# Mask loads ahead of adjacency loads, more row minima in PSUM, and a narrower wait of GpSimd in a two-layer graph kernel

**Profile.** The page is one execution under the profiler, slowest core; times in us unless marked ns, Lnnn a source line. Parts: engine busy times, 40 slices in busy tenths (PEclk is TensorE's granted clock), DMA queues, the critical chain, the costliest instruction groups (busy, mean ns, idle before and its releaser), DMA issues. The chain is left out here.

```text
span 866.3 us, 10947 instructions
## 1 busy us (share of the span) xinstructions
PE 771.0 (89%) x3334; PEld 520.4 (60%) x3334; DVE 661.2 (76%) x871; ACT 597.4 (69%) x892; POOL 378.0 (44%) x413
## 2 busy tenths in 40 slices
PE   5999999999999797999999999697584697869994
PEld 4788888888888685767777754343232243334441
DVE  5999999988756665485987797478999998685732
ACT  5788888868787575766777678455454665758764
POOL 1000000006555454576778697111446546369730
PEclk9999999999999998999999999899896998999997
DMA  8999999997898686898989659756879999789992
GB/s 334 416 415 414 417 416 417 415 359 242 265 311 274 231 281 218 271 316 299 309 305 323 230 149 305 204 145 188 238 222 247 262 266 290 202 231 284 286 284 79
DMA packets 100228, 246.05 MB, mean 284 GB/s; under 512 B 5810, under 2 KB 59220, under 8 KB 83796
## 3 DMA queue, kind: packets, MB, share of 16 engines
q1 hardware_dynamic: 90624, 178.28, 57.2%
q0 software_dynamic: 9216, 67.11, 28.5%
q10 hardware_dynamic: 340, 0.08, 0.0%
HBM read 174.15 MB, written 20.97 MB: 225 GB/s over the span
## 5 line engine op out<-in xcount | busy, mean ns | idle before, releaser
L479 POOL TENSOR_SCALAR turned<-adjT_high 128x512 f32<-128x512 f32 x112 | 81.1, 724 | 288.5 <-ACT adjT_high L901 284.2
L980 DVE TENSOR_TENSOR adjT_low<-ps,adjT_high 128x512 fp32r<-128x512 f32 x184 | 125.1, 687 | 71.1 <-ACT adjT_high L901 70.4
L980 DVE TENSOR_TENSOR split_low<-work,split_high 128x1024 fp32r<-128x1024 f32 x128 | 156.2, 1225 | 17.5 <-ACT split_high L791 6.4
L692 PEld LDWEIGHTS ps<-ident,work 128*128 128x128 f32 x1024 | 127.9, 142 | 55.2 <-issue 33.5
L791 ACT ACTIVATE split_high<-work 128x1024 fp32r<-128x1024 f32 x128 | 135.4, 1061 | 34.9 <-PE ps L554 27.0
L901 ACT ACTIVATE adjT_high<-ps 128x512 fp32r<-128x512 f32 x184 | 109.2, 598 | 68.1 <-PE ps L692 66.7
L692 PE MATMUL ps<-ident,work 128*128 128x128 f32 x1024 | 154.4, 274 | 0.0
L723 PE MATMUL ps<-work,values 128*128 128x512 f32 x256 | 125.0, 640 | 18.1 <-ACT work L881 13.1
L723 PE MATMUL ps<-late_rows,values 128*128 128x512 f32 x256 | 118.8, 616 | 17.7 <-ACT late_rows L881 17.7
L482 POOL TENSOR_SCALAR mask<-turned 128x512 int8<-128x512 f32 x128 | 109.0, 852 | 10.6
L554 PE MATMUL ps<-split_high,adjT_high 128*128 128x512 f32 x256 | 100.5, 393 | 11.3 <-DVE split_low L980 11.3
(11 more groups left out here) (114 smaller groups left out, 1180.3 us busy)
## 6 DMA issues: line engine op xcount, KB each, us to landing
work<-in_adj SPq DMA_DIRECT2D x64, 1024.0 KB, 11.4
work<-in_adj SPq DMA_DIRECT2D x32, 2048.0 KB, 8.2
work<-mask_dram POOLq DMA_DIRECT2D x32, 1024.0 KB, 7.1
late_rows<-mask_dram POOLq DMA_DIRECT2D x32, 1024.0 KB, 7.5
mask_dram<-mask SPq DMA_DIRECT2D x64, 256.0 KB, 6.5
pens<-mask_dram SPq DMA_DIRECT2D x27, 256.0 KB, 6.4
turned_pens<-mask_dram SPq DMA_DIRECT2D x27, 256.0 KB, 5.6
nearest_pens<-mask_dram SPq DMA_DIRECT2D x10, 256.0 KB, 2.8
```

Source lines behind the costliest of these rows:

```text
L479: nc.gpsimd.tensor_scalar(clipped, turned_part(g, k), TINY, 0.0, ALU.min, ALU.max)\
L692: mm = nc.tensor.transpose(ps[:, k % 4, u * P:(u + 1) * P], work[:, s, c:c + P], ident[:, :])
L980: return nc.vector.tensor_tensor(low, whole, high.bitcast(fp32), ALU.subtract)
```

**Old kernel.**

- measured, median of 3: 866.45 us (864.31 to 869.04)
- the profiled execution: 868.02 us, span 866.3 us
- busy: TensorE, VectorE, ScalarE, GpSimd: 771.0, 661.2, 597.4, 378.0 us
- TensorE busy, 240 to 290 and 290 to 340 us: 45.61 and 44.32 of 50 us, granted clock 0.97 and 0.93
- TensorE busy, 600 to 650 and 650 to 700 us: 34.64 and 31.82 of 50 us, granted clock 0.90 and 0.80
- VectorE busy, the same two stretches: 46.39 and 48.70 of 50 us
- DMA engines' busy share, by 50 us from 600 to 800, then 800 to 866: 0.83, 0.93, 0.92, 0.88, 0.80
- last wait of the chain that ended last: 17.77 us from 830.98, a mask addition's DMA

**Computes.**

```python
x_spec = einsum('nk,nc->kc', adj, x)                  # layer 0: a spectral filter
f      = einsum('nk,kc->nc', adj, exp(-evals*t)[:,None] * x_spec)
x = layernorm(x + f)
Wh = x @ W                                            # layer 1: graph attention
e  = leaky_relu((Wh @ a[:128])[:,None] + (Wh @ a[128:])[None,:], 0.2)
e  = where((adj > 0) | eye, e, -9e15)
x  = layernorm(x + softmax(e, axis=1) @ Wh)
```

**Change tried.** Pairs of masks are read ahead of a slot's adjacency piece and mask write, the first two during group 1 and three more during group 3; every such load waits for its own batch of masks. GpSimd waits, before a chunk's mask additions, for the masks up to this chunk's groups and no longer for all of them at chunk 0. Folds of chunk 2 from pair 5 on accumulate in PSUM, as chunk 3's did; four tasks of chunk 3 go from the loop of chunk 1 to that of chunk 2. In the last chunk's loop no `finish_attention` stands between the lifts: those of chunk 2 come after it. ScalarE's early `bend` of a tile, its work on the last group's rows, and TensorE's turning of the minima are placed at other tiles.

```diff
@@ -91,7 +91,7 @@
     }
     FIRST_TASKS = chunk_tasks(0, range(12, 16))
     NEXT_TASKS = chunk_tasks(1, range(12, 16))
-    LATE_TASKS = {1: chunk_tasks(2, range(5, 16)) + chunk_tasks(3, range(5)), 2: chunk_tasks(3, range(5, 16))}
+    LATE_TASKS = {1: chunk_tasks(2, range(5, 16)) + chunk_tasks(3, range(1)), 2: chunk_tasks(3, range(1, 16))}
     TASKS = [task for g in range(2, GROUPS) for task in BACK_TASKS[g]]         + FIRST_TASKS + NEXT_TASKS + LATE_TASKS[1] + LATE_TASKS[2]
     FOLD_STEPS = {
         2: (10, 14, 18, 22),
@@ -354,15 +354,10 @@
                                  mask[:, batch % MASKS, :].rearrange("p (j i n) -> p j i n", i=2, n=GW)[:, :, i, :])\
                         .then_inc(mask_out[batch % MASKS], 16)
 
-            def masks_written(g):
-                for b in range(MASKS):
-                    sp.wait_ge(mask_out[b], (g + 1) * SLOTS // MASKS * 32)
-
             def load_pens(n):
                 c, j = TASKS[n]
                 batch = (2 * c + 1) * SLOTS + j // (KP // 2)
-                if n < IN_BACK:
-                    sp.wait_ge(mask_out[batch % MASKS], (batch // MASKS + 1) * 32)
+                sp.wait_ge(mask_out[batch % MASKS], (batch // MASKS + 1) * 32)
                 if user_before(n) is not None:
                     sp.wait_ge(nearest_taken, 2 * (user_before(n) + 1))
                 elif pen_place(n) in (2, 3, 4):
@@ -382,9 +377,10 @@
             load_x(0)
 
             PENS_LOADED = {
-                2: (2, 0, 0, 0),
-                3: (2, 0, 0, 2),
-                4: (3, 2, 2, 3),
+                1: (0, 0, 0, 2),
+                2: (0, 0, 0, 2),
+                3: (0, 0, 0, 5),
+                4: (0, 2, 2, 3),
                 5: (0, 2, 2, 1),
                 6: (2, 1, 1, 2),
                 7: (2, 2, 1, 0),
@@ -393,19 +389,17 @@
             for g in range(GROUPS):
                 for s in range(SLOTS):
                     sp.wait_ge(adjT_psum, g * TILES + (s + 1) * KP)
+                    for _ in range(PENS_LOADED.get(g, (0,) * SLOTS)[s]):
+                        load_pens(n)
+                        n += 1
                     if g + 1 < GROUPS:
                         load_piece(g + 1, s)
                     write_mask(g, s)
-                    for _ in range(PENS_LOADED.get(g, (0,) * SLOTS)[s]):
-                        load_pens(n)
-                        n += 1
                     if s == 1 and g > 0:
                         sp.wait_ge(x1_ready, g)
                         sp.dma_start(rows_of_group(x1_dram, g - 1), x1_rows[:, (g - 1) % 2, :, :])\
                             .then_inc(x1_out[(g - 1) % 2], 16)
                         load_x(g)
-            masks_written(GROUPS - 1)
-
             def load_many_pens(count):
                 for task in range(n, n + count):
                     load_pens(task)
@@ -429,18 +423,17 @@
                 sp.wait_ge(x1_out[i], 16 * GROUPS // 2)
             load_x1(0)
             n = load_many_pens(IN_NEXT - n)
-            n = load_many_pens(10)
+            n = load_many_pens(6)
             load_x1(1)
-            n = load_many_pens(4)
+            n = load_many_pens(6)
             write_rows(0)
             load_x1(2)
-            n = load_many_pens(4)
+            n = load_many_pens(3)
             write_rows(1)
             load_x1(3)
-            n = load_many_pens(8)
+            n = load_many_pens(len(TASKS) - n)
             write_rows(2)
             load_x1(4)
-            n = load_many_pens(len(TASKS) - n)
             write_rows(3)
             load_x1(5)
             for i in range(4, GROUPS):
@@ -524,8 +517,8 @@
                     if g == GROUPS - 1 and k in EARLY_ADDS:
                         masks_written(1)
                         add_mask(0, EARLY_ADDS.index(k))
-            masks_written(GROUPS - 1)
             for c in range(CHUNKS):
+                masks_written(2 * c + 1)
                 for j in range(len(EARLY_ADDS) if c == 0 else 0, PAIRS):
                     if c > 0:
                         for t in range(0 if j == 0 else 2 * j + 2, min(2 * j + 4, TILES)):
@@ -758,10 +751,10 @@
                             turn_attended(2 * c - 2)
                         if t == 9:
                             turn_attended(2 * c - 1)
-                        if t == 16 and c + 1 < CHUNKS:
+                        if t == 18 and c + 1 < CHUNKS:
                             pe.wait_ge(rows_taken, 2 * c)
                             turn_nearest(c + 1, c + 2)
-                        if t == 20 and c + 1 < CHUNKS:
+                        if t == 22 and c + 1 < CHUNKS:
                             spread_least(c + 2)
             turn_attended(GROUPS - 2)
             turn_attended(GROUPS - 1)
@@ -886,6 +879,10 @@
                 act.wait_ge(probs_used, (c - 1) * TILES + t + 1)
                 nc.scalar.activation(score_tile(t), slope_src[:, c * CHUNK:(c + 1) * CHUNK], ACT.Relu,
                                      bias=steep_dst[:, t:t + 1]).then_inc(bent, 1)
+
+            def bent_after(c, t):
+
+                return max((c - 1) * TILES + t + 4, 13 + t // 3)
 
             EARLY_PROBS = (20, 22, 25, 27, 29, 31)
             for g in range(GROUPS):
@@ -920,12 +917,12 @@
                 for t in range(len(EARLY_PROBS) if c == 0 else 0, TILES):
                     exponent(c, t)
                     if c == 0:
-                        if t == 9:
+                        if t == 7:
                             centre(GROUPS - 1)
                             scale_rows(GROUPS - 1)
-                        if t == 10:
+                        if t == 8:
                             copy_x1T(GROUPS - 1)
-                        if t == 11:
+                        if t == 9:
                             keep_src(GROUPS - 1)
                             keep_values(GROUPS - 1)
                         if t == 24:
@@ -939,9 +936,10 @@
                             for b in range(2):
                                 kept = nc.scalar.activation(first_sum[:, b, :], ps[:, b, :], ACT.Copy)
                             kept.then_inc(first_sum_made, 1)
-                    for early in POOL_TILES:
-                        if c + 1 < CHUNKS and t == (max(early + 2, 13 + early // 3) if c == 0 else early + 2):
-                            bend(c + 1, early)
+                    for n in range(1, CHUNKS):
+                        for early in POOL_TILES:
+                            if c * TILES + t == bent_after(n, early):
+                                bend(n, early)
                     if c > 0:
                         if t == 2 and c > 1:
                             copy_attended(2 * c - 2)
@@ -1121,14 +1119,19 @@
                 dve.wait_ge(dst_ready, j // 2 + 1)
                 dve.wait_ge(nearest_set, 1)
                 dve.wait_ge(nearest_taken, 2 * n + i)
+                if n == IN_NEXT and i == 0:
+                    dve.wait_ge(sumT_ready, GROUPS + 2)
                 pen, here = pen_places[pen_place(n)][:, i, :], minus_dst[:, 2 * j + i:2 * j + i + 1]
                 rows = nearest[:, c * CHUNK:(c + 1) * CHUNK]
-                if c < JOINED:
+                if n < IN_NEXT:
                     taken = nc.vector.scalar_tensor_tensor(rows, pen, here, rows, ALU.add, ALU.min)
                 elif j == 0 and i == 0:
                     taken = nc.vector.tensor_scalar(ps[:, 2:4, :], halves(pen), here, None, ALU.add)
                 elif j == PAIRS - 1 and i == 1:
                     taken = nc.vector.scalar_tensor_tensor(halves(rows), halves(pen), here, ps[:, 2:4, :],
+                                                           ALU.add, ALU.min)
+                elif n == IN_NEXT and i == 0:
+                    taken = nc.vector.scalar_tensor_tensor(ps[:, 2:4, :], halves(pen), here, halves(rows),
                                                            ALU.add, ALU.min)
                 else:
                     taken = nc.vector.scalar_tensor_tensor(ps[:, 2:4, :], halves(pen), here, ps[:, 2:4, :],
@@ -1235,17 +1238,18 @@
             nc.vector.tensor_tensor(first_sum, first_sum, first_shift, ALU.mult).then_inc(factor_used, 1)
             make_shift(1, 2)
 
-            LATE_STEPS = {1: tuple(range(0, 32, 2)), 2: tuple(range(0, 22, 2))}
+            LATE_STEPS = {1: (7, 8, 10, 11, 13, 14, 16, 17, 19, 21, 22, 24),
+                          2: (0, 1, 3, 4, 6, 7, 9, 10, 12, 13, 15, 16, 18, 19, 21)}
             for c in range(1, CHUNKS):
                 finish = iter(())
                 for t in range(TILES):
                     if t not in POOL_TILES:
                         lift(c, t)
-                    if c == 1 and t == 8:
+                    if c == 1 and t == 6:
                         join_sums()
-                    if t == 14:
+                    if t == 14 and c < JOINED:
                         finish = finish_attention(2 * c - 2)
-                    if t == 20:
+                    if t == 20 and c < JOINED:
```

(2 more changed lines are left out.)

**Effect.** Change in run time: -2.9%.

The changed kernel took 841.17 us (median of 3 runs, 840.75 to 841.83) against 866.45 us. The ratio is 0.9707, with a 95% interval from 0.9664 to 0.9751: 25.3 us less. The profiled execution's span went from 866.3 to 839.0 us.

The account below looks back on a forecast made before the run. TensorE paces the second pass, where VectorE can stall it; DMA engines are 80 to 93% busy in the attention stage. Mask stalls 9 + GpSimd's wait 5 + attention stage 8 = 22 us off 866.45: about 845 us, range 831 to 859.

Parts of the forecast that it names:

- GpSimd's wait for all masks: Turn to the attention stage: GpSimd stands 7.4 us ahead of a mask addition; about 5 us should reach the end.
- The stalls on masks: Second pass: folds wait for masks, TensorE stood 12.3 us for VectorE's low parts; earlier loads should save 9 us.
- Lead or place in the queue: Second pass: loads before the adjacency pieces and, for groups 2 and 3, a group earlier, together 9 us.
- the sum of 8 us: Attention stage: long wait removed, folds into PSUM, four pairs moved; 8 us credited, not 30, DMA engines being busy.
- VectorE's long wait of 25.6 us for the turned sums: Attention stage: one of VectorE's waits, 43.3 us in all; finishing chunk 2's rows after chunk 3's lifts removes it.
- the prediction's own warning: Attention stage: mask additions only queue earlier behind the same transfers; part of the case for about 870 us.
- The folds: Attention stage: a fold costs 1482 ns into SBUF, 1284 ns into PSUM; 22 folds move, 4.4 us.
- The strongest way to the other side: VectorE 10 us late for chunk 3's shift, additions queued, pieces delayed: about 870 us; chance of slower 0.05.

**Why the prediction was right, and which of its terms were off.**

The prediction was 845 us, range 831 to 859, and 841.17 us were measured. The main cause of the gain is the end of the stalls, two of them long, in the second pass over the adjacency matrix, where VectorE, in order, waited for mask loads and so stopped TensorE. With the new place and time of these loads alone the kernel took 851.8 us against 865.86 us, 14.1 of the 25.3 us. The rest is two smaller parts. With chunk 2's folds alone put back to SBUF the changed kernel took 849.37 us, 8.2 us more; with GpSimd's wait for all masks alone put back it took 844.82 us, about 3 us more by the ratios to the kernel before, 3.7 by the medians. These three add up to the 25 us. The other parts of the change together gave nothing that shows; only one of them, the later finish of chunk 2's rows, was tried by itself.

The time came out inside the range partly by luck: of the three terms of the sum the first was 5 us too small, the second about 2 too large, and the third was right in total although one of the gains it counted on was not there and the other was twice as large.

- **The stalls on masks: right place, sized too low (9 us forecast, 14 measured).** The forecast took TensorE's idle time of 12.3 us down to 9 because some stalls would be covered by queued matmuls. But idle time of TensorE itself is what is left after such cover; there was nothing to take off. And something was to be added: after idle times of 4.39 and 5.68 us the granted clock was 0.68 and 0.50 for about 5 us each, another 4.1 us of lost work by estimate. 12.3 + 4.1 = 16.4 us; the pass ended 15.7 us earlier in the changed kernel, and 14.8 us earlier with the loads alone, where TensorE still waited 1.4 us.
- **Lead or place in the queue: the prediction took the two as one step, and either is nearly enough.** Loading the masks in earlier groups alone gave 852.6 us, and putting the loads ahead of the adjacency piece and the mask write alone gave 849.19 us, against 865.86 us before.
- **GpSimd's wait for all masks: right place, sized too high (5 us forecast, about 3 measured).** GpSimd stood 7.4 us ahead of a mask addition of chunk 0 until all masks were written. Without this wait chunk 0 was 4 us shorter (72.2 us from the last group's turned sum to chunk 1's shift, 76.1 before, and 76.2 with the wait alone put back). The rest of the 7.4 us did not reach the end: in the changed kernel GpSimd stands 6.9 us for a lift of VectorE soon after.
- **The attention stage: the sum of 8 us was right by luck, its parts were not.** By the traces chunks 1 to 3 gave 12.8 - 6.5 + 1.4 = 7.7 us. The forecast counted on VectorE's long wait of 25.6 us for the turned sums, to be removed by finishing chunk 2's rows after chunk 3's lifts. This step failed, since that wait was never there. It stood at the end of the kernel, behind the last lift, where VectorE has nothing to do until TensorE has finished chunk 3, and in the changed kernel it is 35.0 us long. VectorE's timeline of the kernel before shows it, and the one that the change did remove:

```profile
806.31 0.18 DVE L1174 RECIPROCAL one_over_sum<-ps 128x4 f32<-128x4 f32 x1 [14.89 <-PE ps L603]
...
823.46 6.04 DVE L1079 SCALAR_TENSOR_TENSOR late_rows<-slope_src,slope_dst,ps 128x1024 f32<-128x1024 f32 x5
855.11 0.18 DVE L1174 RECIPROCAL one_over_sum<-ps 128x4 f32<-128x4 f32 x1 [25.61 <-PE ps L603]
```

- **Why the removed wait of 14.89 us gave nothing.** With chunk 2's rows finished between chunk 3's lifts again, and a wait of 11.46 us there, the changed kernel took 841.56 us against 841.17. From the first issue of chunk 3's 16 mask additions to the last landing the traces have 783.4 to 848.8 us before and 757.4 to 821.5 us after: 65.4 and 64.1 us, about 4 us for each of them. That is the prediction's own warning, that additions only queue earlier behind the same transfers, and in this chunk it came true. VectorE's lifts of that chunk ended at 829.5 us before and at 778.6 us after, 50 and 25 us behind the chunk's shift, and the end did not come nearer to the shift by more than 1.4 us. The last addition took 17.77 us before and 23.44 us after.
- **The folds: right direction, sized too low (4.4 us forecast, 8.2 measured).** The forecast took the difference of two means, 1482 ns in SBUF and 1284 ns in PSUM, times 22. But that mean of 35 folds includes those taken while GpSimd lifts nothing, which last 1.28 us in SBUF as well. The folds that move run beside GpSimd's lifts: with them in SBUF a pair took 4.73 us with a lift beside it and 2.69 us without. In the kernel before the 22 folds that ran in chunk 1 took 17.5 + 15.0 + 10.6 = 43.1 us (three groups below, 610 to 702 us), against 22 x 1.287 = 28.3 in PSUM, and VectorE was busy for 89.66 of the chunk's 92 us. The Trainium skill, page "SBUF — State Buffer", section "Who interferes with whom", says that a VectorE instruction with two inputs in SBUF contends with a GpSimd instruction that reads SBUF, and one with at most one such input (outside the two-port modes) does not. The traces agree: in the kernel before, the fold into SBUF reads mask and minima there and takes up to 3.5 us (shortest, median and longest of 44: 1250, 1284 and 3548 ns), and in the changed kernel none of 50 folds that read the minima from PSUM takes over 1.292 us. The one fold there that reads the minima from SBUF and only writes them to PSUM took 6.09 us, beside two lifts: here it counts where the input lies.

```profile
L1127 DVE SCALAR_TENSOR_TENSOR nearest<-turned_pens,minus_dst,nearest 128x1024 f32<-128x1024 int8 x8 | 17.5, 2188 | 0.5
L1127 DVE SCALAR_TENSOR_TENSOR nearest<-pens,minus_dst,nearest 128x1024 f32<-128x1024 int8 x8 | 15.0, 1877 | 0.5
L1127 DVE SCALAR_TENSOR_TENSOR nearest<-nearest_pens,minus_dst,nearest 128x1024 f32<-128x1024 int8 x6 | 10.6, 1770 | 0.4
```

- **The strongest way to the other side came in part.** It was that chunk 2, with 30 folds instead of 22, would make VectorE late for chunk 3's shift by 10 us, and that earlier mask loads would delay the adjacency pieces. Chunk 2 did take 84.0 us instead of 77.5. But right ahead of the shift it was VectorE that waited for TensorE's spread of the minima, which the change has put two tiles later, 10.34 us against 2.55 before:

```profile
750.75 1.42 DVE L1091 SCALAR_TENSOR_TENSOR base_rows<-ps,slope_src 128x512 f32<-128x512 f32 x2 [10.34 <-PE ps L666]
```

  VectorE was also busy for 71.13 us of that chunk instead of 64.48. Whether the later place or the four added tasks cost the 6.5 us wasn't tried. The delay of the pieces did not show: with the loads put ahead of it a piece was issued at 274.95 instead of 274.31 us, and the pass still ended 17.2 us earlier.

**What to carry to other kernels.**

Small loads that an in-order engine needs soon belong ahead of large ones in the same queue, or well before their use, and a stall of a few us on TensorE is to be priced with the clock that follows it. A mean over instructions hides those that collide with another engine: take the mean in the stretch where the change acts. And before a long wait is counted as a gain, look up at what time it stands: one at the end of the program, or ahead of work that queues for a transfer anyway, gives nothing back.

**What the runs showed of the hardware that was not expected.**

GpSimd's lift does not slow down when it meets a fold with two SBUF inputs (2.69 and 2.66 us, and 2.65 to 2.70 beside folds with one). The delay falls on the fold that begins while the lift runs: 3.32 us instead of 1.28, while the fold that had begun 0.9 us before the lift kept its 1.28; a pair goes from 2.69 to 4.73 us. A pair of 256 KB mask loads that left 3.2 us earlier, ahead of a 2 MB piece and two mask writes, was in use within 4.6 us of its issue, and behind them 7.3 us after.
